# Eight residual buffers, one-hot columns in one pass and a moved order of routing steps in the first attention

**Trace summary.** The page is one execution under the profiler, slowest core; times in us unless marked ns, Lnnn a source line. Parts: engine busy times, 40 slices in busy tenths (PEclk is TensorE's granted clock), DMA queues, the critical chain, the costliest instruction groups (busy, mean ns, idle before and its releaser), DMA issues.

```text
span 1582.9 us, 25299 instructions
## 1 busy us (share of the span) xinstructions
PE 1449.4 (92%) x9172; PEld 1267.8 (80%) x9172; DVE 992.3 (63%) x1430; ACT 777.0 (49%) x1372; POOL 332.4 (21%) x349
## 2 busy tenths in 40 slices
PE   4877789889999999999999959989999999999997
PEld 4766679879999999999999947767777887878875
DVE  7578656556666666656656635554377667676684
ACT  3365445433434444444444335455376656565673
POOL 7624632075444543000000022220000000000000
PEclk9988989989999999999999989999999999999999
DMA  6742478766666667666665434543344345353531
GB/s 226 219 127 94 133 264 280 282 210 215 231 219 234 216 208 230 225 211 213 208 216 191 167 120 160 186 186 133 106 134 148 106 142 165 114 145 129 141 100 40
DMA packets 169160, 279.91 MB, mean 177 GB/s; under 512 B 10752, under 2 KB 94208, under 8 KB 167040
## 3 DMA queue, kind: packets, MB, share of 16 engines
q1 hardware_dynamic: 154096, 235.45, 46.6%
q0 software_dynamic: 9552, 33.04, 6.1%
q10 hardware_dynamic: 5440, 10.49, 1.7%
HBM read 218.64 MB, written 60.29 MB: 176 GB/s over the span
## 4 chain that ended last, share of the span: by engine, by line
PE 67%; DVE 11%; ACT 8%; DMA 6%; issue 4%; POOL 1%; SPq 0%; ACTq 0%; DVEq 0%; POOLq 0%
PE up L1465 25%; PE y_ps L1486 12%; PE pj_l L2195 11%; PE o_ps_l L2234 3%; PE t_ps_l L2225 3%; DMA x<-r_d 3%; PE mlp_ps L1805 2%; ACT p_l L2017 2%; DVE w_lo L1394 2%; PE s_ps_l L2215 2%; PE hid_ps L1787 2%; ACT w_hi L1337 2%; DMA w_raw<-in_L_ffn_w 1%; PE pj_l L1007 1%; DVE nmax_l L2098 1%
## 5 line engine op out<-in xcount | busy, mean ns | idle before, releaser
L1465 PE MATMUL up<-xs_hi,w_hi 128*128 128x256 f32 x1280 | 361.9, 283 | 4.6 <-DVE w_lo L1394 4.6
L1465 PE MATMUL up<-xs_lo,w_hi 128*128 128x256 f32 x1280 | 361.0, 282 | 0.0
L1465 PE MATMUL up<-xs_hi,w_lo 128*128 128x256 f32 x1280 | 360.9, 282 | 0.0
L1394 DVE TENSOR_TENSOR w_lo<-w_raw,w_hi 128x3072 fp32r<-128x3072 f32 x80 | 273.2, 3415 | 118.1 <-ACT w_hi L1337 116.5
L1465 PEld LDWEIGHTS up<-xs_hi,w_hi 128*128 128x128 f32 x1280 | 244.3, 191 | 11.6 <-DVE w_lo L1394 7.2
L1465 PEld LDWEIGHTS up<-xs_lo,w_hi 128*128 128x128 f32 x1280 | 244.3, 191 | 2.5
L1465 PEld LDWEIGHTS up<-xs_hi,w_lo 128*128 128x128 f32 x1280 | 244.2, 191 | 0.0
L1337 ACT CAST w_hi<-w_raw 128x3072 fp32r<-128x3072 f32 x80 | 221.3, 2766 | 25.7 <-ACT y_rows L1369 12.9
L2017 ACT ACTIVATE p_l<-s_ps_l,nmax_l 128x512 f32<-128x512 f32 (+3 forms) x256 | 133.6, 529 | 92.4 <-DVE nmax_l L2098 90.0
L2098 DVE TENSOR_REDUCE nmax_l<-s_ps_l 128x1 f32<-128x512 f32 (+3 forms) x256 | 113.3, 484 | 89.7 <-PE s_ps_l L2218 88.7
L1359 ACT ACTIVATE silu<-up 128x512 f32<-128x512 f32 x80 | 48.1, 601 | 213.4 <-PE up L1465 213.4
(11 more groups left out here) (298 smaller groups left out, 2974.5 us busy)
## 6 DMA issues: line engine op xcount, KB each, us to landing
w_raw<-in_L_ffn_w SPq DMA_DIRECT2D x240, 512.0 KB, 4.7
q_stack<-q_moved SPq DMA_DIRECT2D x60, 256.0 KB, 4.5
k_stack<-k_moved SPq DMA_DIRECT2D x60, 256.0 KB, 4.6
q_moved<-q_hi_lo SPq DMA_DIRECT2D x20, 512.0 KB, 2.6
k_moved<-k_hi_lo SPq DMA_DIRECT2D x20, 512.0 KB, 4.5
y_d<-y_rows ACTq DMA_DIRECT2D x20, 512.0 KB, 3.5
xin<-in_L_attn_x SPq DMA_DIRECT2D x4, 1024.0 KB, 6.6
xn_d<-xin SPq DMA_DIRECT2D x4, 1024.0 KB, 4.8
```

Source lines behind the costliest of these rows:

```text
L1394: eng.tensor_tensor(wlo[s][:], raw[:, r, :], whi[s][:].bitcast(F32), ALU.subtract).then_inc(wlo_done, 1)
L1465: last = eng.matmul(up_ps[q][n][:, j * SLOTS:(j + 1) * SLOTS], w[s][:, at], v[:, k, :], start=(step == 0), stop=(step == 3 * KC - 1))
```

**Old kernel.**

- time, median of 3 runs: 1581.13 us (1581.09 to 1587.96)
- profiled execution: 1584.93 us, its span 1582.9 us
- PE busy: 1449.4 us (92%)
- DVE, ACT, POOL busy: 992.3, 777.0, 332.4 us
- PE busy in 160 to 200 us: 29.07 of 40 us, granted clock 0.91
- PE busy in 200 to 240 us: 34.66 of 40 us, granted clock 0.87
- POOL busy in 120 to 160, 160 to 200 us: 16.23, 25.04 us

**Computes.**

```python
x = L0_attn_x                                  # (4, 512, 512) f32
xn = layernorm(x)
x = x + attn0(xn, Wq, bq, Wk, bk, Wv, bv, Wo, bo) + moe(xn, w_gate, w1, w3, w2)
xn = layernorm(x)
x = x + attn1(xn, w_qkv, w_out) + ternary_mlp(xn, w_fc, w_proj)

def attn0(...):      # grouped queries summed to 4 heads of 32, rope, causal softmax, y @ Wo + bo
    ...
def moe(x, w_gate, w1, w3, w2):                # 8 experts, top 2
    probs = softmax(30 * tanh(x @ w_gate / 30))
    _, idx = top_k(probs, 2)
    weights = probs * one_hot(idx).sum(-2)
    for e in range(8):
        h = silu(x @ w1[e]) * (x @ w3[e])
        out = out + h @ w2[e] * weights[:, e:e + 1]
```

**Patch.** The residual tiles get eight buffers in place of four; the first four are loaded as before, the next four behind the first expert weights, and each further one when the store eight tiles back has landed. GpSimd adds the bias to all eight first, and then builds its 32 one-hot columns in one pass, with the products behind them. The tiles' experts are computed in turn 7, the slots in turn 8, their spread in turn 9 (before: slots 7, spread 8, tiles' experts 9). VectorE's first split of expert weights comes behind the output jobs of its turn.

```diff
@@ -194,6 +194,7 @@
     def front_stage():
         NH = HPG * BATCH
         PAIRS = 2
+        RB = 2 * RT
         SCALE = HD ** -0.5
         st, lead = ExitStack(), ExitStack()
 
@@ -266,7 +267,7 @@
         on = sb(st, "o_rows_l0", [P, RT, P])
         oth = sb(st, "ot_hi_l0", [P, SEQ], F32R)
         otl = sb(st, "ot_lo_l0", [P, SEQ], F32R)
-        res = sb(st, "res_l0", [P, RT, D])
+        res = sb(st, "res_l0", [P, RB, D])
         at_place = sb(st, "at_place", [P, TOPK, NT, P], BF16)
         at_chunk = sb(st, "at_chunk", [P, TOPK, NT, SC])
         at_token = sb(st, "at_token", [P, TOPK, NT, 2, SC], BF16)
@@ -471,31 +472,25 @@
 
             def bias_residual(n):
                 eng.wait_ge(res_in[n % RT], 16 * (n // RT + 1))
-                eng.tensor_tensor(res[:, n % RT, :], bo_rows[:], res[:, n % RT, :], ALU.add).then_inc(biased, 1)
+                eng.tensor_tensor(res[:, n % RB, :], bo_rows[:], res[:, n % RB, :], ALU.add).then_inc(biased, 1)
 
             eng.wait_ge(wo_in, 32)
-            for n in range(RT):
+            for n in range(RB):
                 bias_residual(n)
             eng.wait_ge(iota_done, IOTAS)
             eng.wait_ge(placed, 1)
-            place(0, 16)
+            place(0, TOPK * NT)
             eng.wait_ge(placed, 2)
             for k in range(TOPK):
                 for half in range(2):
                     eng.tensor_tensor(at_token[:, k, :, half, :], at_chunk[:, k],
                                       token[:, half].unsqueeze(2).to_broadcast([P, NT, SC]), ALU.mult).then_inc(weighed, 1)
-            bias_residual(4)
-            place(16, 8)
-            bias_residual(5)
-            place(24, 8)
-            bias_residual(6)
-            bias_residual(7)
             eng.wait_ge(token_done, 1)
             eng.wait_ge(xn0_stored, 16)
             eng.wait_ge(xn_stored, 16 * (BATCH - 1))
             eng.wait_ge(stack_in[BATCH - 1], 96)
             early["rows"](eng)
-            for n in range(8, NT):
+            for n in range(RB, NT):
                 bias_residual(n)
 
         def sp(eng):
@@ -549,7 +544,7 @@
             made(eng, ("qkv", BATCH - 1, RT - 1))
 
             def load_res(n):
-                eng.dma_start(res[:, n % RT, :], res_t[n]).then_inc(res_in[n % RT], 16)
+                eng.dma_start(res[:, n % RB, :], res_t[n]).then_inc(res_in[n % RT], 16)
             for n in range(RT):
                 load_res(n)
             move(3)
@@ -557,14 +552,16 @@
             eng.wait_ge(rot_done, RT * BATCH)
             eng.wait_ge(tiles_done, 1)
             early["experts"](eng)
+            for n in range(RT, RB):
+                load_res(n)
             for n in range(NT):
                 if n == RT * LATE:
                     early["next_chunks"](eng)
                 freed(eng, ("out", n // RT, n % RT))
-                eng.dma_start(dst_t[n], res[:, n % RT, :]).then_inc(stored[n % RT], 16)
-                if n >= 1 and n + 3 < NT:
+                eng.dma_start(dst_t[n], res[:, n % RB, :]).then_inc(stored[n % RT], 16)
+                if n >= 1 and n - 1 + RB < NT:
                     eng.wait_ge(stored[(n - 1) % RT], 16 * ((n - 1) // RT + 1))
-                    load_res(n + 3)
+                    load_res(n - 1 + RB)
 
         def stored_all(eng):
             for q in range(RT):
@@ -936,7 +933,8 @@
                     elif what == "out":
                         made(eng, job)
                         eng.wait_ge(biased, RT * g + t + 1)
-                        free(eng.tensor_tensor(res[:, t, :], bank(job), res[:, t, :], ALU.add), job)
+                        n = (RT * g + t) % RB
+                        free(eng.tensor_tensor(res[:, n, :], bank(job), res[:, n, :], ALU.add), job)
 
             soft_a()
             for s in range(LAST):
@@ -949,8 +947,6 @@
                     maximum(s, 0)
                 if not late and 0 <= s - 2 < NH:
                     t_lo(s - 2, 1)
-                if s == NH + 1:
-                    early["split_lo"](eng, 0)
                 if (s - 1, "C") not in SLOT or SLOT[(s - 1, "C")][0][0] != "rank":
                     jobs(s - 1, "C")
                 if s < NH:
@@ -961,8 +957,8 @@
                 if s == NH + 2:
                     early["first_lo"](eng)
                 jobs(s, "B")
-                if s == NH + 2:
-                    early["split_lo"](eng, 1)
+                if s in (NH + 1, NH + 2):
+                    early["split_lo"](eng, s - NH - 1)
                 if s == 2:
                     soft_b()
                 elif s == 3:
@@ -973,14 +969,14 @@
                 elif s == 6:
                     ranks(("rank", 0, 0))
                 elif s == 7:
+                    tiles()
+                elif s == 8:
                     slots()
-                elif s == 8:
+                elif s == 9:
                     across = [P, TOPK * NT, SC]
                     eng.tensor_tensor(at_chunk[:].rearrange("p k t c -> p (k t) c"),
                                       chunk_f[:].rearrange("p k t -> p (k t)").unsqueeze(2).to_broadcast(across),
                                       lane[:, 0:SC].unsqueeze(1).to_broadcast(across), ALU.is_equal).then_inc(placed, 1)
-                elif s == 9:
-                    tiles()
             jobs(LAST - 1, "C")
 
         def pe(eng):
```

**After the run.** The edit saved 0.57% of the run time.

| kernel | median, us | lowest to highest |
|---|---|---|
| before | 1582.63 (11 runs) | 1578.17 to 1590.32 |
| after | 1574.63 (11 runs) | 1568.36 to 1579.46 |

The change makes the kernel 8.0 us faster; the ratio is 0.9943, with a 95% interval of 0.9922 to 0.9963. The profiled span went from 1582.9 to 1574.0 us. Every start in us is read from one profiled execution of its kernel.

What follows compares the result with a forecast made beforehand. It took the chain over VectorE, ScalarE and TensorE in the first attention's last half to delay the experts. Gains 4.5 + 2.5 + 2 = 9 us, perhaps 1 us given back, led to 1573 us, range 1567 to 1580.

Steps and rivals of the forecast that it cites:

- the experts' stage passes the gain on: Expert stage, driven by its own TensorE work: most of the 9 us passes through; a weight transfer may give 1 us back.
- The first term: VectorE step of the tiles' experts, 5.17 us beside GpSimd's products: moved two heads earlier, GpSimd idle, about 4.5 us gained.
- The second term: TensorE's table, waiting for GpSimd's one-hot columns: eight buffers let loads issue early, gaining 2 to 3 of about 4 us.
- The forecast of GpSimd's end near 171 us: GpSimd before the table: start about 145, 32 columns at 0.67 us (21 us), products 5.5 us, done near 171.
- The third term: VectorE's 3.36 us weight split goes behind the outputs, TensorE idles 4.06 us there; second split stays ahead: 1.5 to 3 us.
- The danger that was named: Four loads queue behind 3 MB of weights, columns start near 155, table 10 us late: about 1585 us.

**Why the total was right and its terms were not.**

The main cause: the gain of 8.0 us (1582.63 to 1574.63) comes from the new order of the routing steps and from the later place of VectorE's weight split. What came with the eight buffers (four loads queued behind the expert weights, and eight bias adds on GpSimd that wait for them ahead of its one-hot columns) takes about half of it back. In the kernel before, the order alone brought 11.0 us by the medians (ratio 0.9919), the split alone 6.3 us (0.9966), both together 16.7 us (0.9895; 1583.71 to 1567.01). The whole change, which is those two and the buffers, is at 0.9943. With the four new loads ahead of the expert weights the changed kernel came to 0.9896, within the noise the same as without the buffers.

The forecast was 1573 us, as the sum of three gains at the front's waits (4.5, 2 to 3, and 1.5 to 3 us), passed on by the experts' stage. That the experts' stage passes the gain on was right. The first up-projection came 7.8 us earlier (211.22 to 203.45) and the time fell by 8.0 us.

The first term was 4.5 us for a VectorE step of the tiles' experts, which took 5.17 us beside GpSimd. It was right about the step and wrong about the sum. The step fell to 0.18 us. But upstream of a wait nothing is gained while the other side comes last. TensorE was ready for the table of which token sits in which slot at 165.50 us in place of 172.23, and then stood 5.77 us for GpSimd in place of 2.05. The step that failed is adding this term to the next, though both end at the same wait. The forecast's own working had GpSimd done near 171 us and the table at 174.28 before, which leaves 3.3 us for both terms. The table's start moved by 3.0 us, where the two terms together made 7. The changed kernel with the old order of the routing steps shows it from the other side: the step was short there as well (0.18 us), TensorE was ready at 164.76 us, and the table still started at 182.49 us, 11.2 us later than in the changed kernel. With four buffers the short step may well count: there the new order let both TensorE and GpSimd be ready earlier (165.75 and 163.58 us, in place of 172.23 and 172.20), and how its 11.0 us divide between the short step and the earlier weights is open.

The second term, 2 to 3 us at the table, named the wrong cause: "With eight buffers the loads are issued early." They are not. They stand behind the tiles' experts and six weight transfers, and GpSimd, which now adds all eight biases first, waits for them to 142.13 us, while the slots are known at 135.2. The forecast of GpSimd's end near 171 us was met (171.17), by two errors that cancel: the columns were to start at 145 us and started at 147.10, behind four bias adds of 4.99 us, and a column took 0.58 us (18.54 / 32) and not 0.67. TensorE was ready at 165.50 us and not at 169. What moved the table in the changed kernel is the order: the tiles' experts two turns earlier send the weights at 129.4 us (140.7 with the old order, 145.2 in the kernel before), so that what queues behind them lands earlier. With four buffers and the new order alone, the reload had landed before GpSimd asked for it, and the table started at 166.00 after 0.25 us of idle time.

The third term, 1.5 to 3 us for moving VectorE's 3.36 us weight split behind the output jobs, was mis-sized. The stretch from the table to the first up-projection fell from 36.94 to 32.18 us, 4.8 us, and putting the split alone in its later place took 6.3 us off the kernel before; putting it back alone cost the changed kernel about 7.3 us. On top of the new order with four buffers it was worth about 4 us by the ratios and 5 by the medians. The reason is a chain across three engines that the forecast cut short at the output. The output held TensorE's next instructions, the transposes of the gathered rows; those held ScalarE's second high part (198.33 to 190.33 us), and that the second split, the last head's transposes and the last outputs (205.96 to 198.41 us). Part of the price is the clock: behind its 4.06 us wait at the output TensorE took 1.91 us for those eight transposes, and 1.04 us where it came to them without that wait. The granted clock was 0.70 from 196 to 200 us of the kernel before, and 1.00 from 188 to 192 us of the changed one. That the second split stays ahead of the last outputs was right: TensorE still waits 2.74 us there.

So the terms at the table were too large by 4.0 us and the one behind it too small by 2.8, and the 9 us of the sum stood close to the 8.0 measured by cancellation.

The danger that was named, four loads behind 3 MB of weights with GpSimd starting its columns near 155 us, is real. In the changed kernel the columns started at 147.10. In full the danger came only with the old order put back: columns at 158.36, the table 8.2 us later than before (182.49 against 174.28), and 1587.19 us, 0.29% above before.

The forecast that queued transfers wait for one another agrees with the rows: in the kernel before, the store issued right behind the weights took 8.65 us to land, against a median of 3.7 us for all such stores. The Trainium skill, "DMA: Bandwidth & Descriptors", section "Two DMAs through the same engine are not ordered", says that within one queue of one engine descriptors start in order but are pipelined; this case's rows show the late landing, and do not show the order of single descriptors.

**What to carry to other kernels.**

A saving upstream of a join counts only as far as the join's latest arrival moves, so find what arrives last before adding savings, and read the idle time ahead of the join again afterwards: here it grew from 2.05 to 5.77 us, which said that the other side now sets it. More buffers help only if their first loads are issued when the buffers are free; here four loads put behind a bulk transfer, with an in-order engine that waits for them ahead of urgent work, cost 7 to 9 us. Long work of no urgency goes behind the short work that another engine's queue waits for.

**What the runs showed of the hardware.**

A VectorE step with GpSimd beside it can take many times its own length. The limit to 7 of 24 numbers took 5.16 us while GpSimd ran four multiplications of 1.39 us each (5.55 / 4), and 0.18 us with GpSimd idle. It was held to the end of the fourth, not of the one that was running (143.66 and 143.63 us). The weight split, with two operands in SBUF, took 3.35 us with GpSimd idle (at 194.37 in the changed kernel) and 5.69 us where the split was put back ahead of the outputs and began at 186.62, while GpSimd was adding eight biases in a row (9.92 us from 179.16). The Trainium skill, "SBUF — State Buffer", section "Who interferes with whom", names one port pair that VectorE and GpSimd share, held for a whole instruction, and counts a scalar operation in a two-port mode and a two-input operation among those that need it. The traces agree that such steps are held, and the 5.16 us show that several GpSimd instructions can pass in a row before VectorE gets its turn.

It is not so beside every run of GpSimd's work. VectorE's comparison for the spread of the slots, also with two operands in SBUF, took 1.68 us both in the middle of the one-hot columns (at 131.91 in the kernel before) and with GpSimd idle (at 139.32 in the changed kernel). There GpSimd was held instead: one of its sixteen columns took 2.00 us, where the others took 0.60. That is also why a column looked like 0.67 us in the kernel before (10.70 / 16). What decides which of the two gives way is open.

A wait of TensorE can cost more than its length. The same 32 matmuls of the table took 1.51 us where TensorE came to them after 0.25 us of idle time, and 2.61 us after 5.77 us. The granted clock from 171 to 174 us, right behind that wait, was 0.50. The windows of 160 to 180 us of the changed kernel and of the new order alone, in this order (length, busy time of PE, PEld, DVE, ACT and POOL with counts, granted clock, DMA share, GB/s):

```profile
160.00:180.00 20.00, 13.57 (x105) 11.78 (x104) 9.59 (x20) 8.58 (x25) 13.34 (x17) 0.83 0.19 58
```

```profile
160.00:180.00 20.00, 18.10 (x146) 15.64 (x145) 14.09 (x27) 12.63 (x29) 12.23 (x15) 1.00 0.41 132
```

The granted clock was 0.83 and 1.00, so in the first a part of the stretch ran at 1.2 GHz in place of 2.4. A wait of about 2 us went either way: the table took 2.48 us after 2.05 us of idle time in the kernel before, and 1.51 us after 1.74 us in the kernel with only the later split. The Trainium skill, "TensorE: Matmul & The Clock Gate", section "What's actually happening", says that the throttled clock is the default state and that activity releases it; the fall behind the idle time agrees.
